# The signals of TensorE are given by its sequencer, and the stores are no longer paced

**Profile.** One profiled execution on the slowest core, in us unless ns is written; L12 is line 12 of the kernel. 1 busy time (PEld: TensorE's weight loads), 2 busy tenths in 40 slices (PEclk: granted clock), 3 DMA queues, 4 the chain that ended last, 5 costly groups with the idle time before them and its releaser, 6 DMA issues.

```text
span 265.2 us, 6440 instructions
## 1 busy us (share of the span) xinstructions
PE 232.1 (88%) x1769; PEld 205.4 (77%) x1770; DVE 194.0 (73%) x893; ACT 138.3 (52%) x369; POOL 169.1 (64%) x214
## 2 busy tenths in 40 slices
PE   7979999999969989899984997999999999999400
PEld 6956787778956768587874996999999999999400
DVE  2379999868659799986768689957576766898702
ACT  2246755646534645555667374647565564764000
POOL 5433268784686888586376777777775757677720
PEclk9999999999995999999999999999999999999965
DMA  6999001110010111041023334543332335941963
GB/s 218 319 332 304 21 24 42 41 43 20 24 41 31 41 45 42 31 108 59 10 64 86 97 89 120 134 116 105 94 102 81 100 82 177 306 143 40 307 209 119
DMA packets 31210, 28.95 MB, mean 109 GB/s; under 512 B 4168, under 2 KB 25680, under 8 KB 31184
## 3 DMA queue, kind: packets, MB, share of 16 engines
q1 hardware_dynamic: 25216, 18.80, 25.7%
q0 software_dynamic: 4352, 9.05, 9.9%
q10 hardware_dynamic: 1616, 0.79, 1.0%
HBM read 16.40 MB, written 12.22 MB: 108 GB/s over the span
## 4 chain that ended last, share of the span: by engine, by line
PE 61%; DVE 14%; POOL 6%; ACT 6%; issue 5%; DMA 4%; ACTq 2%; POOLq 1%; SPq 0%
PE weighed L599 9%; PE scores L652 9%; PE scores L550 9%; PE turned L652 9%; PE weighed L670 5%; PE mixed L670 4%; PE turned L573 4%; POOL expert_rows L451 4%; PE mixed L563 3%; PE mixed L564 2%; DVE g L1079 2%; PE scores L644 2%; DVE X L1196 2%; DMA choice_rows<-ysb,ycol 2%; DVE ysb L1086 1%
## 5 line engine op out<-in xcount | busy, mean ns | idle before, releaser
L464 POOL DMA_INDIRECT choice_rows<-ysb,ycol x72 | 71.0, 987 | 28.1 <-DVE ysb L1086 14.7
L451 POOL DMA_INDIRECT expert_rows<-rows,slots x64 | 64.5, 1007 | 27.2 <-issue 12.9
L780 ACT ACTIVATE Wt<-W 128x512 f32 x72 | 44.7, 625 | 16.1 <-issue 16.1
L599 PE MATMUL weighed<-TL,PT 128*128 128x136 f32 x288 | 40.3, 286 | 2.4 <-DVE X L890 1.4
L652 PE MATMUL scores<-xT,Wt 128*128 128x128 f32 x288 | 38.4, 276 | 1.4 <-issue 1.0
L550 PE MATMUL scores<-XX,TL 128*128 128x512 f32 (+3 forms) x96 | 38.1, 507 | 1.0 <-ACT TL L753 1.0
L599 PEld LDWEIGHTS weighed<-TL,PT 128*128 128x128 f32 x288 | 36.2, 193 | 3.4 <-issue 1.8
L652 PE MATMUL turned<-xT,Wt 128*128 128x128 f32 x288 | 38.1, 275 | 0.0
L652 PEld LDWEIGHTS scores<-xT,Wt 128*128 128x128 f32 x288 | 35.0, 192 | 2.1 <-issue 1.2
L652 PEld LDWEIGHTS turned<-xT,Wt 128*128 128x128 f32 x288 | 35.0, 192 | 0.0
L1071 DVE COPY xT<-scores 128x128 f32<-128x128 f32 x72 | 20.7, 289 | 16.4 <-PE scores L644 16.0
(11 more groups left out here) (144 smaller groups left out, 436.3 us busy)
## 6 DMA issues: line engine op xcount, KB each, us to landing
xt<-expert_rows SPq DMA_DIRECT2D x72, 66.0 KB, 2.0
XX<-choice_rows SPq DMA_DIRECT2D x16, 256.0 KB, 3.2
W<-L_ffn_w SPq DMA_DIRECT2D x2, 1024.0 KB, 9.0
choice_rows<-ysb,ycol POOLq DMA_INDIRECT x72, 2.3
X<-L_attn_in_features SPq DMA_DIRECT2D x2, 512.0 KB, 7.7
expert_rows<-rows,slots POOLq DMA_INDIRECT x64, 2.5
out<-X SPq DMA_DIRECT2D x4, 256.0 KB, 5.3
expert_rows<-padrows SPq DMA_DIRECT2D x1, 528.0 KB
```

Source lines behind the costliest of these rows:

```text
L451: nc.gpsimd.indirect_dma_start(xs, bass.IndirectOffsetOnAxis(ap=slots[:, u, k:k + 1], axis=0), rows[:, u % ROWS_RING, k, :], None).then_in ...
L464: nc.gpsimd.indirect_dma_start(yb, bass.IndirectOffsetOnAxis(ap=ycol[:, q, 0:1].bitcast(u32), axis=0), ysb[:, q, :], None).then_inc(y_out[ ...
L599: i = mm(pO[:, 0:VG], PT[:, u % 2, kt * P:(kt + 1) * P], TL[:, keys_of(u)[0] + PAIR * kt, P:], start=kt == 0, stop=kt == blocks(u) - 1)
L780: copy(Wt[:, j % RING, :], W[:, ds(w * (SET // WIDE), SET)], ACT.Copy).then_inc(Wt_rdy, 1)
```

**Starting point.**

| | before |
|---|---|
| time, median of 3 runs | 267.4 us |
| the profiled execution's own time | 267.05 us |
| its span in the profile | 265.2 us |
| PE busy | 232.1 us (88%) |
| DVE busy | 194.0 us (73%) |
| POOL busy | 169.1 us (64%) |
| ACT busy | 138.3 us (52%) |
| share of PE in the chain that ended last | 61% |
| mean granted clock of the PE, of full speed | 0.965 |

**Computes.**

```python
def reference(x, w_q, w_k, w_v, w_o, gate_w, w1, w2, w3):
    x = x + attention(layernorm(x), w_q, w_k, w_v, w_o)
    return x + experts(layernorm(x), gate_w, w1, w2, w3)

def attention(h, w_q, w_k, w_v, w_o):
    q, k, v = (einsum('oi,bsi->bso', w, h) for w in (w_q, w_k, w_v))
    s = einsum('bqd,bkd->bqk', q, k) / sqrt(1024)
    att = softmax(where(causal, s, -inf))
    return einsum('oi,bsi->bso', w_o, einsum('bqk,bkd->bqd', att, v))

def experts(h, gate_w, w1, w2, w3):
    h = h.reshape(-1, 128)
    top_scores, sel = top_k(softmax(h @ gate_w.T), 2)
    # token rows sorted by expert; then for the rows of expert e:
    #   y = (silu(rows @ w1[e]) * (rows @ w3[e])) @ w2[e]
    # and out[token] += y * score, for both choices of the token
```

**Patch.** On the PE, the products raise new semaphores that only the PE's own sequencer waits on (`turned_pe`, `up_pe`, `down_pe`, `xx_pe`, `s_pe`, `tl_pe`, `pt_pe`). A new function `tell` waits on one of them and then raises the semaphore that the other engines know. It stands some products further on in the instruction stream. The weighed product (`pv_mm`) keeps its signal, as do the products of the set-up and the ranks. On GpSimd, a store no longer waits for the product of the following tile.

```diff
@@ -209,6 +209,8 @@
         esum_rdy, einv_rdy, row_rdy = sem("esum_rdy"), sem("einv_rdy"), sem("row_rdy")
         scattered = [sem(f"scattered{gr}") for gr in range(NG)]
         held = sem("held")
+        turned_pe, up_pe, down_pe = sem("turned_pe"), sem("up_pe"), sem("down_pe")
+        xx_pe, s_pe, tl_pe, pt_pe = sem("xx_pe"), sem("s_pe"), sem("tl_pe"), sem("pt_pe")
         listing, list_rdy, pad0_rdy, padded = sem("listing"), sem("list_rdy"), sem("pad0_rdy"), sem("padded")
         xt_in = [sem(f"xt_in{j}") for j in range(LANES)]
         y_out = [sem(f"y_out{q}") for q in range(OUT_LANES)]
@@ -457,10 +459,6 @@
                 pool.wait_ge(y_rdy, r * OUT_LANES + q + 1)
                 if not isinstance(r, int):
                     pool.sem_inc(held, 1)
-                    pool.wait_ge(y_mm, r * OUT_LANES + q + 2)
-                    pool.sem_inc(held, 1)
-                elif r * OUT_LANES + q + 2 <= NT:
-                    pool.wait_ge(y_mm, r * OUT_LANES + q + 2)
                 nc.gpsimd.indirect_dma_start(
                     yb, bass.IndirectOffsetOnAxis(ap=ycol[:, q, 0:1].bitcast(u32), axis=0),
                     ysb[:, q, :], None).then_inc(y_out[q], 16)
@@ -527,6 +525,11 @@
                 if gr is not None:
                     pe.wait_ge(place_rdy, gr + 1)
 
+            def tell(done, count, signal):
+
+                pe.wait_ge(done, count)
+                pe.sem_inc(signal, 1)
+
             def transposes(s):
 
                 if xx_apart(s):
@@ -537,9 +540,9 @@
                 to = xx_bank(s)
                 u = s + XT_LEAD
                 pe.wait_ge(xn_rdy, u + 1)
-                nc.tensor.transpose(to[:, 0:P], xn[:, u % 4, :], identf[:, :]).then_inc(xx_mm, 1)
-
-            def scores(u):
+                nc.tensor.transpose(to[:, 0:P], xn[:, u % 4, :], identf[:, :]).then_inc(xx_pe, 1)
+
+            def scores(u, s):
 
                 pe.wait_ge(tl_ev, n_tl(u - TV_LEAD))
                 k0, w = keys_of(u)[0], blocks(u) * P
@@ -548,7 +551,9 @@
                     first = k0 + PAIR * (c // P)
                     keys = XX[:, first:first + PAIR * (n - 1) + 1:PAIR, :]
                     mm(pS[u % 2][:, c:c + n * P], TL[:, u, 0:P], keys, start=True, stop=c + 512 < w)
-                mm(pS[u % 2][:, w - P:w], identb[:, :], maskb[:, :], start=False, stop=True).then_inc(s_mm, 1)
+                    if c == 0 and has_xx(s):
+                        tell(xx_pe, n_xx(s), xx_mm)
+                mm(pS[u % 2][:, w - P:w], identb[:, :], maskb[:, :], start=False, stop=True).then_inc(s_pe, 1)
 
             def projections(s):
 
@@ -561,7 +566,7 @@
                         mixed_read(s)
                 u = s + TV_LEAD
                 mm(pM[:, 0:P], A_sb[:, :], XX[:, u, :], start=True, stop=True)
-                mm(pM[:, P:P + VG + E], XX[:, u, :], M_sb[:, :], start=True, stop=True).then_inc(tl_mm, 1)
+                mm(pM[:, P:P + VG + E], XX[:, u, :], M_sb[:, :], start=True, stop=True).then_inc(tl_pe, 1)
 
             def turn(u):
 
@@ -572,7 +577,9 @@
                     for kt in range(4 * c, min(4 * c + 4, blocks(u))):
                         i = nc.tensor.transpose(pT[n % 2][:, kt % 4 * P:(kt % 4 + 1) * P],
                                                 Pr[:, u % 2, kt * P:(kt + 1) * P], identf[:, :])
-                    i.then_inc(pt_mm, 1)
+                    i.then_inc(pt_pe, 1)
+                    if c == 0 and has_tl(u):
+                        tell(tl_pe, n_tl(u), tl_mm)
 
             def ranks(gr):
 
@@ -598,7 +605,14 @@
                 for kt in range(blocks(u)):
                     i = mm(pO[:, 0:VG], PT[:, u % 2, kt * P:(kt + 1) * P], TL[:, keys_of(u)[0] + PAIR * kt, P:],
                            start=kt == 0, stop=kt == blocks(u) - 1)
+                    if kt == 0 and is_tile(u + 1):
+                        told(u + 1)
                 i.then_inc(pv_mm, 1)
+
+            def told(u):
+
+                for n in range(chunks(u), chunks(u + 1)):
+                    tell(pt_pe, n + 1, pt_mm)
 
             pe.wait_ge(ident_rdy, 1)
             for _ in range(WARM):
@@ -620,6 +634,7 @@
                 i = mm(pS[1][:, 0:P], wv_sb[:, c, :], woT[:, c, :], start=c == 0, stop=c == FC - 1)
             i.then_inc(M_mm, 1)
             transposes(-XT_LEAD)
+            tell(xx_pe, n_xx(-XT_LEAD), xx_mm)
             pe.wait_ge(wqk_lo_in, 32)
             for c in range(FC):
                 if c == FC // 2:
@@ -632,6 +647,7 @@
             pe.wait_ge(MT_rdy, 1)
             mm(pO[:, 0:E], MT, M_sb[:, VG:], start=True, stop=True).then_inc(MG_mm, 1)
             transposes(1 - XT_LEAD)
+            tell(xx_pe, n_xx(1 - XT_LEAD), xx_mm)
             pe.wait_ge(A_rdy, 1)
             pe.wait_ge(MG_rdy, 1)
             pe.wait_ge(consts, N_CONST)
@@ -641,17 +657,28 @@
                 pe.wait_ge(xt_in[j], 16 * (m + 1))
                 if not isinstance(m, int) or m * LANES + j >= 2:
                     pe.wait_ge(xT_rdy, m * LANES + j - 1)
-                nc.tensor.transpose(bank[j % 2][:, 0:P], xt[:, j, 0:D], identf[:, :]).then_inc(xT_mm, 1)
+                nc.tensor.transpose(bank[j % 2][:, 0:P], xt[:, j, 0:D], identf[:, :]).then_inc(turned_pe, 1)
 
             def up(m, j):
 
-                t = m * LANES + j
+                static, t = isinstance(m, int), m * LANES + j
                 pe.wait_ge(xT_rdy, t + 1)
                 pe.wait_ge(Wt_rdy, t + 1)
                 for c in range(2 * H // P):
+                    if c == 1 and (not static or t >= 1):
+                        tell(up_pe, t, h_mm)
+                        if not static:
+                            tell(turned_pe, t + LEAD, xT_mm)
+                        elif m == 0:
+                            for v in turned(t - 1):
+                                tell(turned_pe, v + 1, xT_mm)
+                        elif t - 1 + LEAD < NT:
+                            tell(turned_pe, t + LEAD, xT_mm)
+                    if c == 2 and (not static or t > LAG):
+                        tell(down_pe, t - LAG, y_mm)
                     i = mm(bank[2 + j % RING][:, c * P:(c + 1) * P], Wt[:, j % RING, c * P:(c + 1) * P],
                            xT[:, j % RING, :], start=True, stop=True)
-                i.then_inc(h_mm, 1)
+                i.then_inc(up_pe, 1)
 
             def down(m, j, w):
                 t = m * LANES + j
@@ -670,7 +697,7 @@
                     i = mm(product_bank(m, j)[:, 0:D], g[:, j % RING, c * P:(c + 1) * P],
                            w2_sb[:, ds(w + c * D, D)],
                            start=c == 0, stop=c == H // P - 1)
-                i.then_inc(y_mm, 1)
+                i.then_inc(down_pe, 1)
 
             def weights_of(m):
 
@@ -701,22 +728,31 @@
             for s in range(1 - XT_LEAD, N_TILES):
                 if s > 1 - XT_LEAD and has_xx(s):
                     transposes(s)
+                    if not is_tile(s + S_LEAD):
+                        tell(xx_pe, n_xx(s), xx_mm)
                 if is_tile(s + S_LEAD):
-                    scores(s + S_LEAD)
+                    scores(s + S_LEAD, s if s > 1 - XT_LEAD else N_TILES)
                 if has_tl(s):
                     projections(s)
+                if is_tile(s + S_LEAD):
+                    tell(s_pe, s + S_LEAD + 1, s_mm)
+                if has_tl(s) and not is_tile(s):
+                    tell(tl_pe, n_tl(s), tl_mm)
                 if is_tile(s):
                     turn(s)
                 if group_at(s, RANK_LAG) is not None:
                     ranks(group_at(s, RANK_LAG))
                 if is_tile(s - PV_LAG):
                     weigh(s - PV_LAG)
+                elif is_tile(s):
+                    told(s)
             pe.wait_ge(list_rdy, 1)
             w = weights_of(0)
             weigh(N_TILES - 1)
             pe.wait_ge(w_in, 48)
-            turn_x(0, 0)
-            turn_x(0, 1)
+            for j in range(2):
+                turn_x(0, j)
+                tell(turned_pe, j + 1, xT_mm)
             for j in range(LANES):
                 step(0, j, w)
             pe.wait_ge(place_rdy, NG)
@@ -735,8 +771,11 @@
             w = weights_of(M_TILES - 1)
             for j in range(LANES):
                 step(M_TILES - 1, j, w)
+            tell(up_pe, NT, h_mm)
+            tell(down_pe, NT - LAG, y_mm)
             for j in range(LANES - LAG, LANES):
                 down(M_TILES - 1, j, w[LIST0 + j])
+                tell(down_pe, NT - LANES + j + 1, y_mm)
 
 
         @block.scalar
```

**Forecast.** The prediction took the PE's passes to bound the routed part, 72 tiles of 1.45 us; 267.4 us plus 1 us for attention, with nothing added for the routed part, gave 268.4 us, between 261 and 275 us.

**After the run.** Change in run time: +6.1%.

The changed kernel takes 283.2 us, the median of ten runs, against 267.2 us of the kernel before: 1.061 times as long, with a 95% interval of 1.058 to 1.064 (a ratio of means, which leaves out one run of the kernel before, of 1307.6 us). The profiled execution spans 281.8 us, before 265.2 us.

What follows compares the result with a forecast made beforehand.

Steps and rivals of the forecast that it cites:

- That the change leaves the PE's passes alone, 1.45 us a tile, and that signals do not cost it anything: Routed part: 72 tiles stay PE-bound at 1.45 us, 104 us in all; numbers of matmuls and signals do not change.
- 0 to 2 us: Routed part: cost of one added wait and increment per signal on the PE's sequencer, and of later signals.
- That later signals cost little there, since the readers run ahead: Routed part: engines that read run several tiles ahead, so later signals fall within the 0 to 2 us counted.
- That the store pacing is off the path: Stores on POOL take 0.99 us in a 1.45 us step; without the wait only the last few could gain time.
- That attention pays about 1 us for signals that come 0.03 us later: Attention: less slack than the routed part; later signals for 32 tiles at about 0.03 us cost 1 us.
- The strongest case against it, 282 us by a drained queue: Sequencer's waits drain the PE's queue, one 0.11 us pass per routed tile, two per attention tile: 15 us; no own chance.

**Why the prediction was wrong.**

The prediction was 268.4 us, between 261 and 275 us; the time is 283.2 us.

The main cause of the loss is that the PE's sequencer, the part that goes through the instruction stream, is made to wait for its own products and no longer runs far enough ahead of the array. With the routed waits in place, but every reader still woken by the product itself, the kernel took 273.3 us; with bare increments at the same places 266.0 us. That is 7.3 us for the waits, and 6.6 us of them stand at the last seven places where the sequencer loads registers for the next eight tiles, 6.1 us of these at the five middle ones, the turns of two loops and the passage between them. In the traces before and with the waits alone such a load takes 0.85 to 0.98 us, behind a branch of up to 0.25 us. In the kernel before, at the turn that was read, it begins 1.1 us ahead of the end of the queued products and is covered; with the waits the loads at those five places begin 0.2 us ahead or less, and the array stands still for about 1 us. Whether the load or the branch weighs more was not tested. With the waits left out of the last four tiles before each load, 1.2 us of lead were back and the kernel took 267.1 us. In attention the same waits alone cost about 3 us more, so the hold accounts for about 10 of the 16 us.

*That the change leaves the PE's passes alone, 1.45 us a tile, and that signals do not cost it anything.* Right: most steps are 1.45 us in every kernel, and bare increments cost nothing. The step from there to "0 to 2 us" in the routed part, which the sum then takes at nothing, failed. It looked at the readers, which run several tiles ahead, and not at the sequencer, whose own lead was in use. The rows showed matmuls without gaps, but they were rows of the array, and none of the sequencer was read: the last of them runs from 198.14 us, and in the same trace the sequencer loads registers from 198.6 us on, at a turn that left no gap. The routed part cost 12.6 us instead (279.3 against 266.7 us without pacing).

*That later signals cost little there, since the readers run ahead.* Too small as well. Signals from the sequencer, in place of the products, took the time from 273.3 to 279.3 us. At a turn of the loop a signal also waits behind the register load: silu of the last tile began 1.54 us after its products had ended, and 0.04 us after them when the products gave the signal (176.86 to 176.90 us in the kernel with waits alone). But this delay explains little of the 6.0 us. Of the difference between the two spans, 6.7 us, 4.0 us lie between the row transposes: 1.8 us before the entry of the loop and 1.5 us in two steps at it, 0.9 us in the third steps after the loads, where `down` takes up the tile whose silu was late, and nothing in the steps that hold the last six loads. Another 2.3 us lie behind the last transpose, where one wait of VectorE for rows of choice_rows takes 8.5 instead of 6.3 us; it varies from 6.6 to 9.0 us among four kernels whose profiled executions lie within 1 us of each other (before, without pacing, with bare increments, with half of the waits). So the cause of these 6.0 us stays open.

*That the store pacing is off the path.* Right: without it the kernel took 266.7 us, ratio 0.996 (0.993 to 0.999).

*That attention pays about 1 us for signals that come 0.03 us later.* The sign was right and the size not: 3.9 us, the step from 279.3 to 283.2 us. The 0.03 us was read from no row. Most of the 3.9 us is again the sequencer's wait and not the lateness: the attention waits alone, with the products still waking the readers, took the time from 266.7 to 269.8 us. One place is the weighed product, held back behind the transposes before it, 1.55 us for twelve passes instead of 1.39 us in the set that was read.

*The strongest case against it, 282 us by a drained queue.* The time was nearly met, and the kind of cause, but not the mechanism: it had one pass lost in each routed tile and two in each of attention. That 282 us lies so near is luck. Most tiles inside the loop lose nothing, with steps of 1.45 us; in the routed part the loss that the waits make comes where the sequencer has other work to do than to hand out products. The chance given to a time slower by over 2% was 0.25.

The Trainium skill, page "TensorE: Matmul & The Clock Gate", section "Architectural detail: the array is 16× 32×32, not 1× 128×128", gives TensorE a queue of 64 entries where the other compute engines have 8. By that, the PE's sequencer can be far ahead of its array; the trace of the kernel before agrees so far as it goes, with 1.1 us of queued passes at 0.11 us each, about ten passes and as many weight loads. No run here shows where the queue is full.

**What to carry to other kernels.**

A sequencer's lead over its engine is a resource: look at the turns of loops, at register loads and branches, for what the lead covers, before a wait on the engine's own work is put into its stream. If such a wait is needed, leave several steps free of it ahead of anything slow that the sequencer itself must do; four tiles of 1.45 us were enough here. An engine that shows no gaps inside a loop says nothing of how much lead it spends at the loop's turn.

**What the runs showed of the hardware.**

Bare semaphore increments on the PE's sequencer, three a tile (one takes 0.05 us in the trace of the changed kernel), were free (266.0 us against 266.7 us without them). With four of eight tiles free of waits, the lead at the turn was 1.2 us instead of 0.2 us. So the sequencer hands out products faster than the array takes them at 0.11 us a pass, though in the trace of the changed kernel it looks as slow as the array, since it was held there at each tile.

A turn of the loop keeps the PE's sequencer from handing out products for 1.5 to 1.6 us, of which the branch is 0.24 us and the register load 0.86 to 0.91 us; with 1.1 us of lead at the start of the load it cost the array little (a step of 1.59 instead of 1.45 us).
